# Message inputs as three F32R products of high and low parts, in place of one F32 product

## The chip, the cores and the metric

The kernel runs on one core of one Trainium2 chip. The metric is the device time of one execution, in microseconds; several executions are measured and their median is given. A profile is one execution of its own.

## What is computed

32 graphs of 256 nodes, 128 features each, go through two residual layers. The second is where the change lies:

```python
h = jnp.maximum(_layernorm(x), 0.0)
x = x + _L1_gnn_ref(h, ...)

def _L1_gnn_ref(x, mask, w_se, b_se, ..., w_msg, b_msg, ...):
    ...
    s = x @ w_se.T + b_se                      # 3 features a node
    sq = jnp.sum(s * s, axis=-1)
    dist = sq[:, :, None] + sq[:, None, :] - 2.0 * einsum('bnd,bmd->bnm', s, s)
    A = jnp.exp(-dist) * mask
    msg = jax.nn.relu(x @ w_msg.T + b_msg)     # 128 a node
    x_nmp = jnp.einsum('bnm,bmd->bnd', A, msg)
    ...
```

Beside it stand two convolutions over the nodes (1 tap and 17 taps) and a GRU-like gate of three parts, fed by both. `w_msg` and `w_se` have the same input, so the kernel computes both in one product: 128 + 3 = 131 columns, the *message inputs*.

## The kernel before

The 32 graphs are worked in 16 pairs; a pair has 4 tiles of 128 nodes. In a loop over pairs (`sweep`, four steps unrolled) all engines work on different stages of neighbouring pairs; the order of the instructions on each engine is written out by hand, and engines hand over through semaphores. A pair's normalised rows are turned by TensorE into `hT` (features on the partitions, 512 nodes along the columns), which exists three times: `hT` in F32 (ScalarE, L910), `hT_hi` rounded to F32R (L904) and `hT_lo`, the rest, also F32R (VectorE, `split_h`, L992).

Most of TensorE's work is done in this split form: `product` (L326 to L331) makes one product of three F32R products, high by high, low by high, and high by low, summed in PSUM. Weights are split the same way in the prologue, into `w_hi` and `w_lo`, whose column ranges (`W1`, `WHH`, `WIH`, and others) are laid out at the top of `build_program`. A few products are plain F32: the aggregations (L342, L494), the projection of the first layer (L352) and the message inputs (L376).

`message_inputs` (L372) waits for `hT` and, for each of the pair's 4 tiles, multiplies the tile of `hT` (stationary) by `wms`, the 131 columns of `front` (moving), into two PSUM banks. Its signal `msg_done` releases VectorE: `distance_operands` (L1009 and on), later `message_bias` (L1088). In a step TensorE runs `first_conv` of the pair, `message_inputs`, the next pair's `aggregate`, part of a long convolution (L401 or L459), and so on (L573 to L650). In the hand-written prologue the first two message blocks stand at L528 and L555.

`front` holds the 128 columns of the first convolution's weights and the 131 of the message inputs. It is loaded once (SP queue, L297); ScalarE copies its first 128 columns into `w_hi` (L805), and VectorE makes the same columns of `w_lo` (L1149), which TensorE waits for ahead of the first `first_conv` (L531).

Of the kernel before, what the change touches and what calls it, by code (L numbers as in the profile page):

```python
# [26 lines left out]
P = 128  # L27
# [5 lines left out]
F32 = mybir.dt.float32  # L33
F32R = mybir.dt.float32r
ACT = mybir.ActivationFunctionType
# [16 lines left out]
def build_program(nc, x, adj, small_in, front_in, taps_in, gates_in, y):  # L52
# [5 lines left out]
    COLS = 2 * N  # L58
    MS = front_in.shape[1] - P
    FEATS = MS - P  # L60
    LAG = 2
    LAST = PAIRS - 1

    W1 = 0
    WHH = W1 + P
    WIH = WHH + 3 * P
    W2 = WIH + 6 * P
    OWN = W2
# [10 lines left out]

    K_ONE = 3 * FEATS  # L80
    K_SQ = K_ONE + 2
    K_RIGHT = 32

    with ExitStack() as ctx:
        def sb(name, shape, dt=F32):
            return ctx.enter_context(nc.sbuf_tensor(name, shape, dt))

        def sem(name):
            return ctx.enter_context(nc.semaphore(name))
# [9 lines left out]
        ps_ms = psum[:, 4:6, :]  # L99
# [4 lines left out]

        ps_ghn_last, ps_r_last, ps_z_last = bank[2], bank[1], (bank[0], bank[6])

        ps_ms_tiles = ps_ms[:, :, 0:2 * MS].rearrange("p b (t c) -> p b t c", t=2)

# [3 lines left out]
        def part_of(stretch, k, count=1):  # L114
            return stretch[:, k * COLS:(k + count) * COLS]

        taps = stretch_a[:, 0:(TAPS + 2) * P].rearrange("p (k o) -> p k o", o=P)
        own_f = stretch_a[:, (TAPS + 2) * P:].rearrange("p (f k o) -> p f k o", f=2, o=P)
        gates_f = sb("gates_f", [P, W2 - WHH])
        front = sb("front", [P, P + MS])  # L120
        w1_f, wms = front[:, 0:P], front[:, P:P + MS]

        w_hi = sb("w_hi", [P, WEND], F32R)
        w_lo = sb("w_lo", [P, WEND], F32R)
        small = sb("small", [P, 3 * P + 14 + FEATS])
        w0, rows = small[:, 0:P], small[:, P:3 * P].rearrange("p (r d) -> p r d", r=2)
# [33 lines left out]
        hT = sb("hT", [P, 4, COLS])  # L160
        hT_hi = sb("hT_hi", [P, 4, COLS], F32R)
        hT_lo = sb("hT_lo", [P, 4, COLS], F32R)
# [9 lines left out]
        shared = part_of(stretch_b, 4).rearrange("p (r c) -> p r c", r=2)  # L172
        feats = sb("feats", [P, TILES, FEATS])
        feats_sq = sb("feats_sq", [P, TILES, FEATS])
        norm_sq = sb("norm_sq", [P, TILES])
# [22 lines left out]

        small_loaded, front_loaded, taps_loaded, gates_loaded = sem("small_loaded"), sem("front_loaded"), sem("taps_loaded"), sem("gates_loaded")
        pool_prep, dve_prep, ident_ready, consts_ready = sem("pool_prep"), sem("dve_prep"), sem("ident_ready"), sem("consts_ready")  # L200
        taps_padded, own_f_ready = sem("taps_padded"), sem("own_f_ready")
        plain_hi, own_hi, rest_hi, vectors_ready = sem("plain_hi"), sem("own_hi"), sem("rest_hi"), sem("vectors_ready")
        w1_lo_ready, own_lo, rest_lo, gates_lo = sem("w1_lo_ready"), sem("own_lo"), sem("rest_lo"), sem("gates_lo")
        gates_hi, own_turned, rest_turned, neg_ready, plain_lo = sem("gates_hi"), sem("own_turned"), sem("rest_turned"), sem("neg_ready"), sem("plain_lo")
# [13 lines left out]
        hT_hi_ready, hT_ready, c1_hi_ready, c1_ready = sem("hT_hi_ready"), sem("hT_ready"), sem("c1_hi_ready"), sem("c1_ready")  # L218
# [15 lines left out]
        rstd1_ready, shift1_ready, hT_lo_ready, c1_lo_ready = sem("rstd1_ready"), sem("shift1_ready"), sem("hT_lo_ready"), sem("c1_lo_ready")  # L234
# [14 lines left out]
        def sweep(eng, step):  # L249
# [4 lines left out]
            with eng.Fori(4, 1 + steady, 4) as i:  # L254
                for d in range(4):
                    step(i + d, d)
            for h in range(4 + steady, PAIRS + LAG - 1):
                step(h, h % 4)

        def exists(n):  # L260

            return not isinstance(n, int) or 0 <= n < PAIRS
# [14 lines left out]
        @block.sync  # L277
        def _(sp):
            def load(n, q):
                for b in range(2):  # L280
                    sp.dma_start(ADJ[q][:, b], adj_pairs[n, :, b]).then_inc(adj_loaded[q][b], 16)
                sp.dma_start(X[q][:], x_pairs[n]).then_inc(x_loaded[q], 16)

            def reload(n, q):
                sp.wait_ge(h0_ready, 2 * (n - 1))
                sp.wait_ge(xb_ready, n - 1)
                load(n, q)

            for q in range(2):
                sp.sem_inc(y_stored[q], 16)  # L290
            for b in range(2):
                sp.dma_start(ADJ[0][:, b], adj_pairs[0, :, b]).then_inc(adj_loaded[0][b], 16)
            sp.dma_start(X[1][:], x_pairs[1]).then_inc(x_loaded[1], 16)
            for b in range(2):
                sp.dma_start(ADJ[1][:, b], adj_pairs[1, :, b]).then_inc(adj_loaded[1][b], 16)
            sp.dma_start(taps[:, 1:TAPS + 1, :].rearrange("p k o -> p (k o)"), taps_in).then_inc(taps_loaded, 16)
            sp.dma_start(front[:], front_in).then_inc(front_loaded, 16)  # L297
            reload(2, 0)
            sp.dma_start(gates_f[:], gates_in).then_inc(gates_loaded, 16)
            reload(3, 1)  # L300

            def step(h, d):
                if exists(h + 2):
                    reload(h + 2, d % 2)
                if exists(h - 3):
                    q = (d + 1) % 2
                    sp.wait_ge(out_ready, h - 2)
                    sp.dma_start(y_pairs[h - 3], OUT[q][:]).then_inc(y_stored[q], 16)

            sweep(sp, step)  # L310
            sp.wait_ge(out_ready, LAST)
            sp.dma_start(y_pairs[LAST - 1], OUT[1 - LAST % 2][:]).then_inc(y_stored[1 - LAST % 2], 16)
            for b in range(2):
                t = slice(b * NT, (b + 1) * NT)
                sp.wait_ge(out_ready, PAIRS + b)
                sp.dma_start(y_pairs[LAST][:, t, :], OUT[LAST % 2][:, t, :]).then_inc(y_stored[LAST % 2], 16)
            for q in range(2):
                sp.wait_ge(y_stored[q], 16 * (PAIRS // 2 + 1 + (q == LAST % 2)))
# [3 lines left out]
        def _(pe):  # L322
# [48 lines left out]

            def message_inputs(n, d):  # L372

                pe.wait_ge(hT_ready, n + 1)
                for t in range(TILES):
                    last = pe.matmul(ps_ms_tiles[:, t // 2, t % 2, :], hT[:, d, t * P:(t + 1) * P], wms,  # L376
                                     start=True, stop=True)
                last.then_inc(msg_done, 1)

            c1_parts, sums_parts = (c1_hi, c1_lo), (sums_hi, sums_lo)  # L380
# [142 lines left out]
            own_weights(1, bank[4])  # L523
            pe.wait_ge(own_lo, 1)
            own_weights(4, bank[2])
            pe.wait_ge(front_loaded, 16)
            pe.wait_ge(own_lo, 3)
            message_inputs(0, 0)  # L528
            pe.wait_ge(hT_lo_ready, 1)
            transpose_h(1)  # L530
            pe.wait_ge(w1_lo_ready, 1)  # L531
            pe.wait_ge(consts_ready, 16)
            pe.wait_ge(own_lo, 4)
            first_conv(0, 0)
# [38 lines left out]
            def step(h, d):  # L573
# [48 lines left out]
                if exists(n):  # L622
                    if exists(h + 1):
                        pe.wait_ge(x1_ready, h + 2)
                    if is_first(n):
                        pe.wait_ge(gates_lo, 1)
                    product(ps_ghn, weight(WHH + g), hp, True, True).then_inc(ghn_done, 1)
                    if exists(h - 3):
# [3 lines left out]
                    pe.wait_ge(nmp_lo_ready, n + 1)  # L632
                    product(ps_r, weight(WHH + r), hp, True, False)
                    product(ps_r, weight(WIH + 3 * P + r), mp, False, False)
# [6 lines left out]
                if exists(n):  # L641
                    if exists(h + 1):
                        pe.wait_ge(hT_lo_ready, h + 2)
                    product(ps_z, weight(WHH + z), hp, True, False)
                    product(ps_z, weight(WIH + 3 * P + z), mp, False, False).then_inc(nmp_used, 1)
# [8 lines left out]
            def last_gates():  # L654
# [4 lines left out]
                cp, mp = (xc_hi[:], xc_lo[:]), (nmp_hi[q][:], nmp_lo[q][:])  # L659
                product(ps_ghn_last, weight(WHH + g), hp, True, True).then_inc(ghn_done, 1)  # L660
                product(ps_r_last, weight(WHH + r), hp, True, False)
# [38 lines left out]
        def _(act):  # L700
# [101 lines left out]
                           ACT.Copy).then_inc(rest_hi, 1)  # L802
            copy_u(0, ps_u, uT_early)
            act.wait_ge(front_loaded, 16)
            act.activation(w_hi[:, W1:WHH], w1_f, ACT.Copy).then_inc(plain_hi, 1)  # L805
            act.wait_ge(u_done, 1)
            relu_h0(1, 1)
            copy_adj(2, 2, graphs=(0,))
# [127 lines left out]
            for b in range(2):  # L936
                c = slice(b * N, (b + 1) * N)
# [3 lines left out]
            for b in range(2):  # L941
                c = slice(b * N, (b + 1) * N)
# [6 lines left out]
        def _(dve):  # L949
# [50 lines left out]

            left_right_hi = both_sides(0, K_RIGHT + FEATS, (FEATS, 2), (1, FEATS))
            left_right_lo = both_sides(2 * FEATS, K_RIGHT - 2 * FEATS, (1, FEATS))
            left_right_sq_hi, left_right_sq_lo = (both_sides(K_SQ + k, K_RIGHT - 2) for k in range(2))
# [39 lines left out]
                dve.memset(taps[:, at, :], 0.0).then_inc(taps_padded, 1)  # L1043
            for at in (0, HALF + 1):
                dve.memset(own_f[:, :, at, :], 0.0).then_inc(taps_padded, 1)
            dve.wait_ge(dve_prep, 2)
            dve.memset(k_node[:, :, K_ONE:K_ONE + 2].bitcast(F32), 1.0).then_inc(consts_ready, 1)
            dve.memset(k_node[:, :, K_RIGHT + K_SQ:K_RIGHT + K_SQ + 2].bitcast(F32), 1.0).then_inc(consts_ready, 1)
# [80 lines left out]
            def combine_rows(n):  # L1129
# [16 lines left out]
            residual0(0, 0, 0)  # L1146
            measure_rows(0, 0)
            dve.wait_ge(plain_hi, 1)
            dve.tensor_tensor(w_lo[:, W1:WHH], w1_f, w_hi[:, W1:WHH].bitcast(F32),  # L1149
                              ALU.subtract).then_inc(w1_lo_ready, 1)  # L1150
            combine_rows(0)
            measure_x(2, 0)
# [133 lines left out]
            for b in range(2):  # L1286
                c = slice(b * N, (b + 1) * N)
                dve.tensor_tensor(n_in[:, c], ps_gin[:, c], rg[:, c], ALU.add).then_inc(n_in_ready, 1)
            finish(LAST - 1, 1 - LAST % 2, (LAST - 1) % 4)
            for b in range(2):  # L1290
                c = slice(b * N, (b + 1) * N)
# [6 lines left out]
            for b in range(2):  # L1298
                t = slice(b * NT, (b + 1) * NT)
# [185 lines left out]
```

## Time and profile before

| | |
|---|---|
| runs shown | 378.0, 378.79, 379.97 us |
| median | 378.79 us |
| the profiled execution's own time | 377.94 us |
| its span, first to last instruction | 376.2 us |
| TensorE busy | 369.6 us (98%) |
| VectorE, ScalarE, GpSimd busy | 275.9, 257.3, 162.2 us |

PE is TensorE's matmul side and PEld its weight loads, which run beside matmuls; DVE is VectorE, ACT ScalarE, POOL GpSimd, SP the queue that issues most transfers. A record of an instruction has a start and a duration; the durations of matmuls overlap, as they are pipelined, so what a matmul costs is read from the spacing of starts and not from its duration. L376 is line 376 of the kernel.

### The profile page before, as it was taken

The page shows a single profiled execution, that of the slowest core. Times are in us where ns is not written, and L with a number is a line of the kernel's source. Part 1 is how long each engine was busy: PE and PEld are TensorE (multiplying, and loading weights), DVE is VectorE, ACT ScalarE, POOL GpSimd, SP SyncE. Part 2 cuts the span into 40 slices and gives each one's busy share as a digit, 9 for nine tenths or more (in the row PEclk, how much of TensorE's full clock was granted, in tenths as well). Part 3 has the DMA queues.
Part 4 walks back from the last instruction along what each step waited for, and adds up shares of the span by engine and source line. Part 5 has one row for each costly group of instructions (what it writes and reads, how often), then busy time and mean ns, then how long its engine had stood idle before and what let it go on. Part 6 is the DMA issues. An engine that isn't in the chain of part 4 may idle for free.

```text
span 376.2 us, 7104 instructions
## 1 busy us (share of the span) xinstructions
PE 369.6 (98%) x2355; PEld 334.0 (89%) x2355; DVE 275.9 (73%) x784; ACT 257.3 (68%) x584; POOL 162.2 (43%) x191
## 2 busy tenths in 40 slices
PE   8999999999999999999999999999999999999997
PEld 8767889898998989898998989899998989888986
DVE  5778758586885779586795879587795869366675
ACT  4788886768695876768696776858597776562342
POOL 3567656355352546345351556345361555131000
PEclk9999999999999999999999999999999999999999
DMA  8612010030120303020020303020020000000001
GB/s 299 219 37 84 2 52 35 0 108 7 42 73 2 112 2 116 0 84 30 28 84 0 112 0 112 0 77 34 22 92 0 30 0 30 0 30 0 30 0 56
DMA packets 9963, 19.16 MB, mean 51 GB/s; under 512 B 1104, under 2 KB 1616, under 8 KB 9808
## 3 DMA queue, kind: packets, MB, share of 16 engines
q1 hardware_dynamic: 9648, 18.36, 14.1%
q10 hardware_dynamic: 288, 0.47, 0.4%
q8 instruction: 14, 0.23, 0.2%
q14 instruction: 13, 0.11, 0.1%
HBM read 14.62 MB, written 4.19 MB: 50 GB/s over the span
## 4 chain that ended last, share of the span: by engine, by line
PE 92%; ACT 3%; DVE 1%; DMA 1%; POOL 1%; issue 1%; SPq 0%; ACTq 0%; POOLq 0%; DVEq 0%
PE psum L459 16%; PE psum L401 15%; PE psum L330 10%; PE psum L331 10%; PE psum L329 10%; PE psum L342 7%; PE psum L494 7%; PE psum L352 4%; PE psum L376 3%; PE psum L484 2%; PE psum L358 2%; PE psum L364 2%; PE psum L418 1%; PE psum L419 1%; DMA ADJ<-in_adj 1%; PE psum L474 1%
## 5 line engine op out<-in xcount | busy, mean ns | idle before, releaser
L1355 POOL TENSOR_TENSOR c_lo<-c,c_hi 128x512 fp32r<-128x512 f32 x16 | 24.9, 1555 | 84.0 <-DVE k_node L1025 84.0
L1311 POOL TENSOR_TENSOR roots<-powers,minus_half 128x8 f32<-128x8 f32 x16 | 26.3, 1645 | 44.2 <-ACT adjT L713 43.1
L1084 DVE TENSOR_TENSOR nmp_lo<-psum,nmp_hi 128x512 fp32r<-128x512 f32 x16 | 11.1, 691 | 32.8 <-ACT nmp_hi L794 32.8
L1363 POOL TENSOR_TENSOR sums_lo<-sums,sums_hi 128x650 fp32r<-128x650 f32 x16 | 23.5, 1472 | 23.3 <-ACT sums_hi L744 23.3
L770 ACT ACTIVATE kL<-psum 32x256 fp32r<-32x256 f32 x32 | 12.0, 375 | 29.1 <-PE psum L474 28.6
L342 PE MATMUL psum<-adjT,h 128*128 128x256 f32 x128 | 30.8, 380 | 0.9 <-ACT h L719 0.9
L494 PE MATMUL psum<-kern,msg 128*128 128x256 f32 x128 | 30.2, 379 | 0.0
L1075 DVE TENSOR_TENSOR kern<-kern,adjT 128x512 f32<-128x512 f32 x32 | 23.4, 772 | 9.1 <-ACT kern L780 4.9
L459 PE MATMUL psum<-sums_hi,w_lo 128*128 128x256 f32 x168 | 29.7, 288 | 0.0
L329 PE MATMUL psum<-hT_hi,w_hi 128*128 128x512 f32 (+1 forms) x65 | 29.3, 450 | 0.0
L459 PE MATMUL psum<-sums_lo,w_hi 128*128 128x256 f32 x168 | 28.6, 288 | 0.0
L713 ACT ACTIVATE adjT<-ADJ 128x256 f32<-128x256 f32 x64 | 25.7, 406 | 3.7 <-POOL roots L1311 1.9
L459 PE MATMUL psum<-sums_hi,w_hi 128*128 128x256 f32 x168 | 28.2, 292 | 0.0
L719 ACT ACTIVATE h<-X,shift,scale 128x128 f32<-128x128 f32 x64 | 26.5, 482 | 2.3 <-POOL shift L1317 2.3
L494 PEld LDWEIGHTS psum<-kern,msg 128*128 128x128 f32 x128 | 24.1, 189 | 3.8
L401 PE MATMUL psum<-c_hi,w_hi 128*128 128x256 f32 x160 | 26.0, 302 | 0.7 <-ACT c_hi L757 0.7
L342 PEld LDWEIGHTS psum<-adjT,h 128*128 128x128 f32 x128 | 23.1, 190 | 4.0 <-ACT adjT L713 1.1
L794 ACT ACTIVATE nmp_hi<-psum 128x512 fp32r<-128x512 f32 x16 | 9.5, 597 | 24.1 <-PE psum L331 24.1
L331 PE MATMUL psum<-hT_lo,w_hi 128*128 128x512 f32 (+1 forms) x65 | 25.6, 394 | 0.0
L330 PE MATMUL psum<-hT_hi,w_lo 128*128 128x512 f32 (+1 forms) x65 | 25.6, 393 | 0.0
L1326 POOL TENSOR_TENSOR rstd<-power,minus_half 128x4 f32<-128x4 f32 x16 | 16.3, 1018 | 19.3 <-DVE power L968 19.3
L459 PEld LDWEIGHTS psum<-sums_hi,w_hi 128*128 128x128 f32 x168 | 23.5, 189 | 0.7 <-issue 0.3
(181 smaller groups left out, 1093.4 us busy)
## 6 DMA issues: line engine op xcount, KB each, us to landing
ADJ<-in_adj SPq DMA_DIRECT2D x32, 256.0 KB, 3.3
X<-in_x SPq DMA_DIRECT2D x15, 256.0 KB, 3.5
out_y<-stretch_a SPq DMA_DIRECT2D x15, 256.0 KB, 2.1
stretch_a<-in_taps SPq DMA_DIRECT2D x1, 1088.0 KB, 7.9
gates_f<-in_gates SPq DMA_DIRECT2D x1, 576.0 KB, 4.9
X<-in_x ACTq DMA_DIRECT2D x1, 256.0 KB, 2.6
out_y<-stretch_a SPq DMA_DIRECT2D x2, 128.0 KB, 1.8
small<-in_small ACTq DMA_DIRECT2D x1, 200.5 KB, 3.7
```

The lines of the kernel that those rows point to most:

```text
L329: pe.matmul(out, lh, rh, start=first, stop=False)
L330: pe.matmul(out, ll, rh, start=False, stop=False)
L331: return pe.matmul(out, lh, rl, start=False, stop=last)
L342: last = pe.matmul(out[:, b * N:(b + 1) * N], h0[:, b * NT + mt, :], adjT[d][:, b, mt, :], start=mt == 0, stop=mt == NT - 1)
L401: last = pe.matmul(ps_own[p][:, z * N:(z + 1) * N].rearrange("p (g j) -> p g j", g=4), w(w_lo if part == 1 else w_hi, OWN + ((z * 2 + p) * ...
L459: last = pe.matmul(out.rearrange("p (g j) -> p g j", g=4), w(w_lo if part == 1 else w_hi, at + t * P), sums_parts[part == 2][:, signal, :, ...
L494: last = pe.matmul(ps_nmp[:, b * N:(b + 1) * N], msg[:, b * NT + mt, :], edges[:, b, mt, :], start=mt == 0, stop=mt == NT - 1)
L713: act.activation(adjT[d][:, b, mt, :], ADJ[q][:, b, mt, :], ACT.Copy, accum_out=powers0[:, 1, t:t + 1]).then_inc(adjT_copied, 1)
L719: last = act.activation(h0[:, t, :], X[q][:, t, :], ACT.Relu, scale=scale0[:, t:t + 1], bias=shift0[:, t:t + 1])
L1311: pool.tensor_tensor(roots0[q][:], powers0[:], minus_half[:], ALU.pow).then_inc(roots0_ready, 1)
L1355: pool.tensor_tensor(c1_lo[:, :, 2 * q:2 * q + 2, 2:2 + QPH], c1[q][:, :, C1PAD:C1PAD + N].rearrange("p b (j f) -> p f b j", f=4), c1_hi[: ...
L1363: pool.tensor_tensor(sums_lo[:, :, 2 * q:2 * q + 2, 1:SROW], sums[:, :, :, 0:SROW - 1], sums_hi[:, :, 2 * q:2 * q + 2, 1:SROW].bitcast(F32 ...
```

## The change

The weights of the message inputs get columns of their own in `w_hi` and `w_lo`, 132 wide (131 and one column of zeros). `message_inputs` makes three F32R products per tile in place of one F32 product and waits for the high and the low part of `hT` in place of `hT` itself. ScalarE's copy and VectorE's subtraction take 260 columns in place of 128; VectorE sets the added column to zero and signals it, and ScalarE waits for that. In the prologue TensorE waits for the low part of the weights ahead of the first message block.

```diff
+    MSW = MS + MS % 2
...
     W1 = 0
-    WHH = W1 + P
+    WMS = W1 + P
+    WHH = WMS + MSW
...
-        ps_ms_tiles = ps_ms[:, :, 0:2 * MS].rearrange("p b (t c) -> p b t c", t=2)
+        ps_ms_tiles = ps_ms[:, :, 0:2 * MSW].rearrange("p b (t c) -> p b t c", t=2)
...
-        front = sb("front", [P, P + MS])
-        w1_f, wms = front[:, 0:P], front[:, P:P + MS]
+        front = sb("front", [P, P + MSW])
...
-            sp.dma_start(front[:], front_in).then_inc(front_loaded, 16)
+            sp.dma_start(front[:, 0:P + MS], front_in).then_inc(front_loaded, 16)
...
             def message_inputs(n, d):
-                pe.wait_ge(hT_ready, n + 1)
+                pe.wait_ge(hT_hi_ready, n + 1)
+                pe.wait_ge(hT_lo_ready, n + 1)
                 for t in range(TILES):
-                    last = pe.matmul(ps_ms_tiles[:, t // 2, t % 2, :], hT[:, d, t * P:(t + 1) * P], wms,
-                                     start=True, stop=True)
+                    c = slice(t * P, (t + 1) * P)
+                    out = ps_ms_tiles[:, t // 2, t % 2, :]
+                    pe.matmul(out, hT_hi[:, d, c], w_hi[:, WMS:WMS + MSW], start=True, stop=False)
+                    pe.matmul(out, hT_hi[:, d, c], w_lo[:, WMS:WMS + MSW], start=False, stop=False)
+                    last = pe.matmul(out, hT_lo[:, d, c], w_hi[:, WMS:WMS + MSW], start=False, stop=True)
                 last.then_inc(msg_done, 1)
...
-            pe.wait_ge(front_loaded, 16)
+            pe.wait_ge(w1_lo_ready, 1)
             pe.wait_ge(own_lo, 3)
             message_inputs(0, 0)
             pe.wait_ge(hT_lo_ready, 1)
             transpose_h(1)
-            pe.wait_ge(w1_lo_ready, 1)
...
             act.wait_ge(front_loaded, 16)
-            act.activation(w_hi[:, W1:WHH], w1_f, ACT.Copy).then_inc(plain_hi, 1)
+            act.wait_ge(front_padded, 1)
+            act.activation(w_hi[:, W1:WMS + MSW], front[:], ACT.Copy).then_inc(plain_hi, 1)
...
+            dve.memset(front[:, P + MS:P + MSW], 0.0).then_inc(front_padded, 1)
...
             dve.wait_ge(plain_hi, 1)
-            dve.tensor_tensor(w_lo[:, W1:WHH], w1_f, w_hi[:, W1:WHH].bitcast(F32),
+            dve.tensor_tensor(w_lo[:, W1:WMS + MSW], front[:], w_hi[:, W1:WMS + MSW].bitcast(F32),
                               ALU.subtract).then_inc(w1_lo_ready, 1)
```

## Rows read from the trace of the kernel before

**Rows 1.** The page's busy time, share of the span and instructions of each engine

```profile
PE 369.6 (98%) x2355; PEld 334.0 (89%) x2355; DVE 275.9 (73%) x784; ACT 257.3 (68%) x584; POOL 162.2 (43%) x191
```

**Rows 2.** Windows, 50 to 331 us: length, busy per engine, clock, DMA

```profile
50.00:331.00 281.00, 281.00 (x1814) 257.39 (x1813) 212.26 (x598) 202.32 (x458) 128.30 (x144) 1.00 0.13 43
```

**Rows 3.** Chain of waits, one steady step: start, us, what

```profile
138.77 0.23 PE psum L331
139.01 0.89 PE psum L376 x8
139.90 1.73 PE psum L342 x8
```

**Rows 4.** Line 376, the message inputs: duration ns min/median/max, first and last start

```profile
L376 PEld LDWEIGHTS psum<-front,hT x128: 186/190/192, 28.2 to 331.3; 128*128 128x128 f32 x128
L376 PE MATMUL psum<-front,hT x128: 272/275/275, 28.3 to 331.4; 128*128 128x131 f32 x128
```

**Rows 5.** Timeline of PE around one message block: start us, us, what

```profile
157.52 0.40 PE L329 MATMUL psum<-xc_hi,w_hi 128*128 128x512 f32 x1
...
160.32 1.05 PE L376 MATMUL psum<-front,hT 128*128 128x131 f32 x8
161.21 1.89 PE L342 MATMUL psum<-adjT,h 128*128 128x256 f32 x8
```

**Rows 6.** Line 484, the kernel matrix, F32R: as rows 4

```profile
L484 PEld LDWEIGHTS psum<-kR,kL x64: 186/188/192, 36.8 to 337.5; 128*128 128x128 f32 x64
L484 PE MATMUL psum<-kR,kL x64: 274/282/357, 36.8 to 337.6; 128*128 128x256 f32 x64
```

**Rows 7.** Chain of waits: F32R of 256 columns, F32 of 128 columns

```profile
83.60 3.65 PE psum L401 x30
...
143.16 0.89 PE psum L352 x8
```

**Rows 8.** Timeline of weight loads after a wait: first load, first two together

```profile
36.76 0.19 PEld L484 LDWEIGHTS psum<-kR,kL 128*128 128x128 f32 x1 [0.57 <-DVE msg L1088]
36.76 0.30 PEld L484 LDWEIGHTS psum<-kR,kL 128*128 128x128 f32 x2 [0.57 <-DVE msg L1088]
42.85 0.14 PEld L358 LDWEIGHTS psum<-ident,xn 128*128 128x128 f32 x1 [0.39 <-issue]
42.85 0.20 PEld L358 LDWEIGHTS psum<-ident,xn 128*128 128x128 f32 x2 [0.39 <-issue]
```

**Rows 9.** Chain of waits in the prologue

```profile
28.48 0.89 PE psum L376 x8
...
36.27 1.04 DVE RES L985 x4
...
41.09 1.66 ACT xn L786 x4
```

**Rows 10.** Timeline of PE at the second and the last message block

```profile
40.41 1.05 PE L376 MATMUL psum<-front,hT 128*128 128x131 f32 x8
...
42.88 0.63 PE L358 MATMUL psum<-ident,xn 128*128 128x128 f32 x4 [0.21 <-ACT xn L786]
...
330.67 1.05 PE L376 MATMUL psum<-front,hT 128*128 128x131 f32 x8
...
332.45 0.99 PE L401 MATMUL psum<-c_hi,w_hi 128*128 128x256 f32 x6 [0.74 <-ACT c_hi L757]
```

**Rows 11.** Timeline of VectorE and ScalarE in the prologue: start us, us, what

```profile
7.13 0.87 DVE L953 BATCH_NORM_STATS2 stats<-X 128x6 f32<-128x128 f32 x4 [1.89 <-DMA X<-in_x]
...
14.23 0.30 ACT L805 ACTIVATE w_hi<-front 128x128 fp32r<-128x128 f32 x1
...
17.92 0.27 DVE L1149 TENSOR_TENSOR w_lo<-front,w_hi 128x128 fp32r<-128x128 f32 x1
...
17.99 1.16 ACT L810 ACTIVATE w_hi<-gates_f 128x1152 fp32r<-128x1152 f32 x1 [1.13 <-DMA gates_f<-in_gates]
...
22.04 1.13 DVE L985 SCALAR_TENSOR_TENSOR RES<-psum,roots,msg 128x128 f32<-128x128 f32 x4 [1.45 <-PE psum L352]
```

**Rows 12.** Timeline of VectorE behind the message block of rows 5

```profile
162.76 0.16 DVE L1009 TENSOR_TENSOR feats<-psum,small 128x12 f32<-128x12 f32 x1
```

More of the change, by code:

```diff
@@ L200, in build_program @@
         pool_prep, dve_prep, ident_ready, consts_ready = sem("pool_prep"), sem("dve_prep"), sem("ident_ready"), sem("consts_ready")
-        taps_padded, own_f_ready = sem("taps_padded"), sem("own_f_ready")
+        taps_padded, own_f_ready, front_padded = sem("taps_padded"), sem("own_f_ready"), sem("front_padded")
         plain_hi, own_hi, rest_hi, vectors_ready = sem("plain_hi"), sem("own_hi"), sem("rest_hi"), sem("vectors_ready")
```

## The prediction

> **What bounds the kernel now.** I read the page's busy table first: TensorE (PE) is busy for 98% of the span [rows 1]. The windows say where, and at what clock: from 50 to 331 us PE is busy for the whole 281.00 us, at a granted clock of 1.00, the higher of its two levels, 2.4 GHz [rows 2]. So what PE idles lies outside that stretch. The chain of waits within it is PE alone, one block of products handing over to the next, and the message inputs are one link: 8 records, 0.89 us [rows 3]. In the steady part whatever the PE stream gains or loses therefore moves the end by as much, and the question is how fast PE gets through one message block before and after.
>
> **What the block costs now.** One pair of graphs has four tiles, each one F32 product of 131 columns. 16 pairs make 64 products, and the trace has 128 matmul records and 128 weight loads of that line: an F32 product is two of each [rows 4]. In the timeline the block runs from its first matmul to the first of the aggregation behind it, 160.32 to 161.21 us: 0.89 us for 8 records, 111 ns each [rows 5].
>
> **What it costs after.** Three F32R products per tile are 12 per pair. The products of the kernel matrix are F32R, 4 per pair, and have 64 records for 16 pairs: one record and one weight load each [rows 6]. So 8 records become 12, and the price of one is the open term, as no F32R product here has fewer than 256 columns. Two things run in one record: the moving columns pass, and beside them the next weights load.
>
> The columns alone would be cheap. F32R products of 512 columns follow each other in 2.80/12 = 233 ns (157.52 to 160.32 us [rows 5]), those of 256 columns in 3.65/30 = 122 ns [rows 7]. The line through both is 0.436 ns a column, so 122 - 124 x 0.436 = 68 ns at 132 columns, and 132 x 0.436 = 58 ns with nothing fixed.
>
> The weight load does not shrink with the moving columns: it is 128 columns wide before and after. Its price shows where PE had waited and two loads follow each other at once: the first alone took 0.19 us, the two together 0.30, so the second load ended 0.11 us behind the first, 107 ns at the least if the first took its median of 188 [rows 6, 8]. That this is the load's own price and not the way such rows are recorded is shown by the transposes, where the second load ended 0.06 us behind the first, 0.20 against 0.14 [rows 8]. F32 products of 128 columns are no faster than those of 131 either, 0.89 us for 8 as well [rows 7]. At 132 columns the load is thus longer than the 58 to 68 ns of moving, and I take 111 ns a record, the spacing that PE shows for narrow F32 products, whose loads are as long (190 ns against 188 [rows 4, 6]). The ends: 107 ns from below, and 122 ns from above, if what a product of 256 columns costs sticks to a narrow one as well.
>
> A block then takes 12 x 0.111 = 1.335 us in place of 0.89: **+0.445 us** (0.394 to 0.574).
>
> **Where it counts.** Of 16 blocks, 13 (pairs 2 to 14) lie in the stretch without idle: 13 x 0.445 = 5.79. The first block, at 28.48 us, is on the chain, which goes on over VectorE and ScalarE to the normalised rows of 41.09 [rows 9]: +0.445. The second, at 40.41, runs while ScalarE still normalises, and PE then idles 0.21 us for it [rows 10]: 0.445 - 0.21 = +0.235. The last, at 330.67, stands ahead of a 0.74 us wait for a copy of the first convolution's result [rows 10], which swallows it: 0, and +0.445 if that wait were gone. **Sum +6.5 us** (5.7 to 8.4).
>
> **What costs nothing.** The block's new waits, for both parts of the transposed rows, are those that the first convolution ahead of it in the loop already makes; the wait that it drops ends before these. In the prologue the wait for the low part of the weights moves ahead of the first block, with the second transpose and the first convolution queued behind it. That part is made at 17.92 us [rows 11] and PE comes to it at 28.48 [rows 9], ten microseconds later. ScalarE's copy of the weights grows from 128 to 260 columns: between nothing more than its 0.30 us and twice that. What is queued behind it is the second pair's relu and some copies, and then ScalarE waits 1.13 us for a load [rows 11], which takes up the rest. VectorE's subtraction likewise grows by 0 to 0.28 us, and VectorE then idles 1.45 us ahead of the second residual [rows 11]. The extra memset of one column stands ahead of a 1.89 us wait of VectorE for a load, and ScalarE, which now waits for it, comes to its copy at 14.23 [rows 11]. The weights' own transfer keeps its place in the queue and its bytes. I take 0 for all of this; if a cover failed it would be 0.3 us, once. In the loop the block ends at 160.32 + 1.05 = 161.37, and VectorE starts on the features at 162.76, 1.4 us later [rows 5, 12], so a block that is 0.45 us longer makes nobody late behind it. The F32 copy of the rows stays, as VectorE and PE still read it.
>
> **Sum.** The profiled execution took 377.94 us (its span of 376.2 and 1.7 around it): 384.4. The median shown, 378.79, stands 0.85 higher, so for a median I forecast **385.3 us**. With the bounds of the term, the cover of 0.3 and the spread of the runs shown (0.8 below the median, 1.2 above) its own range is 383.7 to 388.7.
>
> **Rivals.** *The columns bound, not the load* (not slower). If loads beside 132 moving columns go faster than rows 8 show, a record takes 68 ns: 12 x 0.068 - 0.89 = -0.07 a block, over some 14.5 blocks -1.1 us, 377.7; at 58 ns -2.8, 376.0. It decides below 74 ns a record, where 12 equal the 8 of now. For it: F32R at 512 and 256 columns goes by columns [rows 5, 7]. Against it: 0.11 us between loads that nothing else held up [rows 8]. The Trainium skill, in "FP8 and Floating Point Precision" (TensorE Precision Notes), counts true FP32 as four passes through the array; by that three single passes would save a quarter of the 0.89 us, 3.2 us in all. The Trainium skill's "TensorE: Matmul & The Clock Gate" (Weight-path perf modes) has a fast weight load, on for 128 weights of any type but FP32, that would let the columns bound; here the F32R loads last as long as the F32 ones, 188 against 190 ns [rows 4, 6], so the trace shows no sign of it.
>
> *One load serves two products.* The first two products of a tile have the same stationary tile. If the second load fell away, a tile would be two products of 68 ns, and then the third, behind which the next tile loads for 111: 247 ns, 0.99 a block, +0.10, over 14.5 blocks +1.4: 380.2. Against it: every matmul record shown has its load [rows 4, 6].
>
> *Narrow F32R products are dear.* Nothing here excludes that one costs as much as a whole F32 product, 222 ns: 12 x 0.222 - 0.89 = +1.78 a block; 13 of them 23.1, the first 1.78, the second 1.57, the last 1.04 beyond its 0.74 wait: +27.5, 406.3. For it only that no row shows a narrow one; against it, that 256 columns take 122 ns.
>
> **Numbers.** 0.5%, about what a measurement of this kernel can tell from no change, is 1.9 us. Load-bound as forecast 0.74; one load for two 0.08; columns bound 0.07; dear 0.11. The first two make 0.82, so the range is 379.5 to 388.7. Slower by over 0.5%: 0.74 + 0.11 = 0.85. Within 0.5%: 0.08 and 0.04 of the columns case, 0.12. Faster: the lower edge of that case, 0.03.
>
> **What would show it.** Right: the message line with 192 matmul records and 192 loads, spaced 107 to 122 ns; a link of some 1.33 us in the chain; PE without idle from 50 us on; the wait ahead of the last pair's convolution shrunk from 0.74 to about 0.3 us. Wrong: loads well under 107 ns apart, 128 of them in place of 192, records far over 122 ns, or new idle of PE behind the block.

## The result, and the profile after

The changed kernel takes 384.27 us (median of 4 runs, 383.97 to 384.44), the kernel before 378.39 beside it: 5.88 us more, a ratio of 1.0148 (95% interval 1.0132 to 1.0164). The forecast was 385.3. The profiled execution has a span of 382.6 us.

The busy table and the window of the steady stretch show that nothing but PE's stream has grown: PE is as dense as before, and the other engines do what they did [rows 1, 2].

```profile
PE 375.8 (98%) x2419; PEld 341.0 (89%) x2419; DVE 275.6 (72%) x785; ACT 257.7 (67%) x584; POOL 162.1 (42%) x191
```

```profile
50.00:337.00 287.00, 286.95 (x1872) 264.17 (x1873) 211.72 (x597) 203.68 (x463) 128.90 (x144) 1.00 0.13 42
```

64 more records than the 2355 of before, 64 more loads: 12 records a block in place of 8. The rows of the three lines that took the place of L376 (duration ns min/median/max, first and last start) say the same, 64 each, each with its own load [rows 4]:

```profile
L380 PEld LDWEIGHTS psum<-w_hi,hT_hi x64: 186/192/193, 29.3 to 338.1; 128*128 128x128 f32 x64
L380 PE MATMUL psum<-w_hi,hT_hi x64: 222/273/319, 29.3 to 338.1; 128*128 128x132 f32 x64
...
L381 PEld LDWEIGHTS psum<-w_lo,hT_hi x64: 187/192/192, 29.4 to 338.2; 128*128 128x128 f32 x64
...
L382 PEld LDWEIGHTS psum<-w_hi,hT_lo x64: 190/192/192, 29.5 to 338.3; 128*128 128x128 f32 x64
```

The timeline of the weight loads in one steady block (start, duration) is the row to learn from, beside [rows 8]:

```profile
163.52 0.19 PEld L380 LDWEIGHTS psum<-w_hi,hT_hi 128*128 128x128 f32 x1
163.75 0.19 PEld L381 LDWEIGHTS psum<-w_lo,hT_hi 128*128 128x128 f32 x1
163.85 0.19 PEld L382 LDWEIGHTS psum<-w_hi,hT_lo 128*128 128x128 f32 x1
163.97 0.19 PEld L380 LDWEIGHTS psum<-w_hi,hT_hi 128*128 128x128 f32 x1
164.08 0.19 PEld L381 LDWEIGHTS psum<-w_lo,hT_hi 128*128 128x128 f32 x1
...
164.86 0.19 PEld L382 LDWEIGHTS psum<-w_hi,hT_lo 128*128 128x128 f32 x1
164.97 0.19 PEld L343 LDWEIGHTS psum<-adjT,h 128*128 128x128 f32 x1
```

From the block's second load to the aggregation's first, 11 loads take 1.22 us, 111 ns each. The block's matmuls follow the loads at the same spacing (from PE's timeline):

```profile
163.74 0.22 PE L380 MATMUL psum<-w_hi,hT_hi 128*128 128x132 f32 x1
163.80 0.28 PE L381 MATMUL psum<-w_lo,hT_hi 128*128 128x132 f32 x1
163.91 0.28 PE L382 MATMUL psum<-w_hi,hT_lo 128*128 128x132 f32 x1
...
164.92 0.28 PE L382 MATMUL psum<-w_hi,hT_lo 128*128 128x132 f32 x1
165.03 0.43 PE L343 MATMUL psum<-adjT,h 128*128 128x256 f32 x1
```

Measured as in [rows 5], from its first matmul to the next block's first, the block takes 1.29 us. That understates it. The first record's load was done under the product ahead of it (163.52 + 0.19 = 163.71), so the second record starts 0.06 us behind the first, when its own load, begun at 163.75, still runs. The last load that the stream waits for is the aggregation's own, begun at 164.97, and its price appears one record later: the aggregation's first record lasts 0.43 us, where before it lasted 0.38.

```profile
161.21 0.38 PE L342 MATMUL psum<-adjT,h 128*128 128x256 f32 x1
```

A spacing of starts at the edge of a group is no price; the loads' spacing is.

### The profile page after: what moved, and what is told of

The parts are those of the page before. It is cut to its first block, busy times and chain, and to the rows that moved or that the text cites. A ratio compares the mean times of both kernels' runs of the same rounds, so it can differ in the third digit from the quotient of the medians.

```text
span 382.6 us, 7235 instructions
## 1 busy us (share of the span) xinstructions
PE 375.8 (98%) x2419; PEld 341.0 (89%) x2419; DVE 275.6 (72%) x785; ACT 257.7 (67%) x584; POOL 162.1 (42%) x191
## 4 chain that ended last, share of the span: by engine, by line
PE 92%; ACT 3%; DMA 3%; issue 1%; DVE 1%; POOL 0%; SPq 0%; POOLq 0%; DVEq 0%; ACTq 0%
PE psum L464 16%; PE psum L406 15%; PE psum L331 9%; PE psum L332 9%; PE psum L330 9%; PE psum L499 7%; PE psum L343 6%; PE psum L353 3%; PE psum L489 2%; PE psum L359 2%; PE psum L382 2%; PE psum L381 2%; PE psum L365 2%; DMA gates_f<-in_gates 2%; PE psum L380 2%; DMA ADJ<-in_adj 1%
## 5 line engine op out<-in xcount | busy, mean ns | idle before, releaser
L464 PE MATMUL psum<-sums_hi,w_lo 128*128 128x256 f32 x168 | 29.8, 288 | 0.0
L464 PE MATMUL psum<-sums_lo,w_hi 128*128 128x256 f32 x168 | 28.7, 289 | 0.0
L464 PE MATMUL psum<-sums_hi,w_hi 128*128 128x256 f32 x168 | 28.1, 292 | 0.0
L406 PE MATMUL psum<-c_hi,w_hi 128*128 128x256 f32 x160 | 25.9, 301 | 0.4 <-ACT c_hi L761 0.4
L464 PEld LDWEIGHTS psum<-sums_hi,w_hi 128*128 128x128 f32 x168 | 23.5, 189 | 0.6 <-issue 0.2
```

The source lines that it names most:

```text
L406: last = pe.matmul(ps_own[p][:, z * N:(z + 1) * N].rearrange("p (g j) -> p g j", g=4), w(w_lo if part == 1 else w_hi, OWN + ((z * 2 + p) * ...
L464: last = pe.matmul(out.rearrange("p (g j) -> p g j", g=4), w(w_lo if part == 1 else w_hi, at + t * P), sums_parts[part == 2][:, signal, :, ...
```

## The experiments

In all of them the clearest measure is not the median but the steady stretch of the profile: the time from the first matmul of pair 2's message block to that of pair 15's, 13 steps. In the traces of before and of the changed kernel these rows of PE's timeline give 330.67 - 52.17 = 278.50 us and 337.18 - 53.78 = 283.40:

```profile
52.17 0.38 PE L376 MATMUL psum<-front,hT 128*128 128x131 f32 x2
```

```profile
53.78 0.22 PE L380 MATMUL psum<-w_hi,hT_hi 128*128 128x132 f32 x1
...
337.18 0.22 PE L380 MATMUL psum<-w_hi,hT_hi 128*128 128x132 f32 x1
```

So the 13 steps got longer by 4.90 us, where the prediction had 5.79. In every trace used below the granted clock of this stretch is 1.00. The experiments ask what a record's price is, and where the other 0.9 went. The same stretch in every kernel (each ratio is to runs of the kernel before on the same chip, whose medians lie from 378.39 to 378.56):

| kernel | records a block | 13 steps, us | median, us | ratio to before (95%) |
|---|---|---|---|---|
| before | 8 (F32) | 278.50 | 378.39 | 1 |
| changed | 12 | 283.40 | 384.27 | 1.0148 (1.0132 to 1.0164) |
| before, room of 528 bytes | 8 (F32) | 277.83 | 377.75 | 0.9975 (0.9964 to 0.9985) |
| before, room of 16 bytes | 8 (F32) | 277.79 | 377.99 | 0.9988 (0.9978 to 0.9998) |
| before, room of 512 bytes | 8 (F32) | 278.43 | 378.38 | 0.9999 (0.9990 to 1.0008) |
| changed, weights at the end | 12 | 284.44 | 385.24 | 1.0171 (1.0157 to 1.0185) |
| changed, 256 columns | 12 | 284.61 | 385.36 | 1.0171 (1.0155 to 1.0186) |
| changed, 66 columns | 12 | 283.41 | 383.65 | 1.0139 (1.0122 to 1.0156) |
| changed, two products | 8 | 277.79 | 377.70 | 0.9984 (0.9973 to 0.9995) |
| changed, 12 half loads more | 24 | 293.71 | 395.95 | 1.0465 (1.0435 to 1.0495) |
| changed, one product | 4 | 274.54 | 374.73 | 0.9897 (0.9881 to 0.9913) |
| before, 66 columns | 8 (F32) | 278.48 | 378.29 | 1.0003 (0.9990 to 1.0015) |

### Is it the load or the columns?

**256 columns.**

```diff
-                    pe.matmul(out, hT_hi[:, d, c], w_hi[:, WMS:WMS + MSW], start=True, stop=False)
+                    pe.matmul(out, hT_hi[:, d, c], w_hi[:, WMS + MSW - N:WMS + MSW], start=True, stop=False)
...
```

> The changed kernel with 256 moving columns a product (W1's last 124 columns are multiplied as well and their results left unread). Theory L (the weight load sets the price of a narrow record): a record goes from 112 to about 122 ns, what F32R products of 256 columns take elsewhere, +0.12 us a block over 14.5 blocks: +1.8 us, about 386.1. Theory C (narrow records pay by the column): a record goes from 112 to about 217 ns, +1.26 us a block, +18 us: about 402.

Measured: 385.36, and 284.61 - 283.40 = 1.21 us more over 156 records, 8 ns each. The loads stand 0.12 us apart (timeline of the weight loads, one block):

```profile
164.19 0.19 PEld L381 LDWEIGHTS psum<-w_lo,hT_hi 128*128 128x128 f32 x1
164.31 0.19 PEld L382 LDWEIGHTS psum<-w_hi,hT_lo 128*128 128x128 f32 x1
164.43 0.19 PEld L380 LDWEIGHTS psum<-w_hi,hT_hi 128*128 128x128 f32 x1
```

Nearly twice the columns cost 7% more a record. Theory L holds (it had 122 ns a record and 386.1), theory C is out by 16 us.

**66 columns.**

```diff
-                    out = ps_ms_tiles[:, t // 2, t % 2, :]
+                    out = ps_ms_tiles[:, t // 2, t % 2, MSW // 2:MSW]
...
```

> The changed kernel with the moving side cut to the last 66 of 132 columns; the first 66 message columns are left out. Theory L (the weight load sets the price): nothing moves, 112 ns between loads, 384.3. Theory C (price by the column): a record falls by at least 66 x 0.436 = 29 ns, -0.35 us a block over 14.5 blocks, -5 us: 379 or less.

Measured: 283.41 us over the 13 steps against 283.40. Half the columns give nothing back there; that the median, 383.65, is 0.6 us under the changed kernel's is not in these steps.

**Half loads.** The same moving columns, but a narrower load:

```diff
+                for t in range(TILES):
+                    c = slice(t * P, t * P + P // 2)
+                    out = ps_ms_tiles[0:P // 2, t // 2, t % 2, :]
+                    pe.matmul(out, hT_hi[:, d, c], w_hi[:, WMS:WMS + MSW], start=True, stop=False)
...
```

> The changed kernel with 12 more products a block ahead of its own: the same ones with only the first 64 of each tile's 128 nodes as stationary columns, written to the same place and then overwritten. Theory L (the load sets the price, and by its width): each of the 12 added records costs half a load, 56 to 68 ns, whichever of load and 132 moving columns is longer: +0.67 to +0.82 us a block, over 14.5 blocks +9.7 to +11.9 us, 394 to 396. Rival (a fixed price of a narrow F32R record, whatever its load): 112 ns each, +1.34 a block, +19.5 us, 404.

Measured: 395.95 (two executions, 395.23 and 396.67), and 293.71 - 283.40 = 10.31 us for 156 added records, 66 ns each. In the timeline of the loads those of 64 columns follow each other 0.06 us apart, and the full ones behind them 0.11:

```profile
168.24 0.13 PEld L381 LDWEIGHTS psum<-w_lo,hT_hi 128*64 128x64 f32 x1
168.30 0.14 PEld L382 LDWEIGHTS psum<-w_hi,hT_lo 128*64 128x64 f32 x1
168.37 0.13 PEld L380 LDWEIGHTS psum<-w_hi,hT_hi 128*64 128x64 f32 x1
...
168.87 0.14 PEld L382 LDWEIGHTS psum<-w_hi,hT_lo 128*64 128x64 f32 x1
168.93 0.19 PEld L386 LDWEIGHTS psum<-w_hi,hT_hi 128*128 128x128 f32 x1
169.04 0.19 PEld L387 LDWEIGHTS psum<-w_lo,hT_hi 128*128 128x128 f32 x1
169.15 0.19 PEld L388 LDWEIGHTS psum<-w_hi,hT_lo 128*128 128x128 f32 x1
```

This is the experiment that settles it: with 132 F32R columns moving in both groups, the price follows the width of the load, and a record of 132 moving columns can pass in 63 ns (168.24 to 168.87 in ten steps) when its load lets it. So there is no fixed price of a narrow F32R record. A load of half the columns also means half as many output partitions, and no run parts the two; that it is the load rests on the 0.11 us between full loads that nothing else held up [rows 8].

**F32 with 66 columns.** Whether the form of before is held by its loads too:

```diff
-                    last = pe.matmul(ps_ms_tiles[:, t // 2, t % 2, :], hT[:, d, t * P:(t + 1) * P], wms,
+                    last = pe.matmul(ps_ms_tiles[:, t // 2, t % 2, 65:MS], hT[:, d, t * P:(t + 1) * P], wms[:, 65:MS],
```

> The kernel before with its F32 product cut to the last 66 of 131 columns; the first 65 message columns are left out. If F32's records are bound by their loads as well (theory L), the block stays at 0.89 us for 8 records and the time at 378.4. If F32 pays by the column, a record of 66 columns takes about 58 ns, the block 0.47, and the time falls by 14.5 x 0.42 = 6 us to about 372.4.

Measured: 378.29, no change. In the chain of waits of this kernel the block is a link of 0.84 us in place of 0.89, and the aggregation behind it 1.78 in place of 1.73, the same shift across the group's edge as above [rows 3]:

```profile
160.84 0.84 PE psum L376 x8
161.68 1.78 PE psum L342 x8
```

At these widths both forms are counted in loads: two for an F32 product, three for the split one.

### Records in place of time

**Two products.**

```diff
-                    pe.matmul(out, hT_hi[:, d, c], w_lo[:, WMS:WMS + MSW], start=False, stop=False)
```

> The changed kernel without the middle product, high by low: the low part of the weights is left out of the message inputs. 8 records a block in place of 12. If the price is one weight load a record (theory L), the block falls by 4 x 112 = 0.45 us to what the F32 block takes, and the time to that of the kernel before, about 378.1. If the added time sat elsewhere (waits of the prologue, a slower neighbour), part of it would stay: 380 or more.

Measured: 377.70, and 283.40 - 277.79 = 5.61 us less for 52 records: 108 ns each. The time is that of the kernel before and a little under it, so nothing of the added time sits elsewhere. The "little under" is the subject of the next part.

**One product.**

```diff
-                    pe.matmul(out, hT_hi[:, d, c], w_hi[:, WMS:WMS + MSW], start=True, stop=False)
-                    pe.matmul(out, hT_hi[:, d, c], w_lo[:, WMS:WMS + MSW], start=False, stop=False)
-                    last = pe.matmul(out, hT_lo[:, d, c], w_hi[:, WMS:WMS + MSW], start=False, stop=True)
+                    last = pe.matmul(out, hT_hi[:, d, c], w_hi[:, WMS:WMS + MSW], start=True, stop=True)
```

> The changed kernel with the high by high product alone: both low parts are left out of the message inputs, which then carry F32R's precision only. 4 records a block in place of 12. Theory L (a weight load a record): 8 x 0.111 = 0.89 us a block less; at the 0.86 us a step that the step of the room-only run against the changed kernel gives for 8 records, 13 steps make 11.1 and the first two blocks 1.2: 384.2 - 12.3, about 371.9, below the kernel before. If another engine becomes the bound once PE's step is shorter, part of it is lost to waits of PE in the steady stretch: 374 or more.

Measured: 374.73, below both kernels, but 2.8 us above the 371.9 of theory L. The last four records gave 277.79 - 274.54 = 3.25 us over 13 steps, 62 ns each in place of 108. The timeline of one step shows the handover that had been covered:

```profile
160.70 0.69 DVE L1278 TENSOR_TENSOR stretch_a<-psum,stretch_a 128x512 f32<-128x512 f32 x1
160.81 0.64 PEld L380 LDWEIGHTS psum<-w_hi,hT_hi 128*128 128x128 f32 x4
161.04 0.56 PE L380 MATMUL psum<-w_hi,hT_hi 128*128 128x132 f32 x4
...
161.61 0.19 PEld L343 LDWEIGHTS psum<-adjT,h 128*128 128x128 f32 x1 [0.16 <-issue]
```

The aggregation's first load now comes after an idle of 0.16 us, put down to issue. The aggregation writes the bank that VectorE's sum at L1278 reads, and the program has it wait for that sum, which ends at 160.70 + 0.69 = 161.39; the load starts 0.22 us behind that end. With 8 or 12 records that wait ends while the block still runs; with 4 it does not. The 12 steps that have this wait (pair 2's has none) agree: the aggregation's first load starts 0.22 to 0.27 us behind the end of that sum in eight of them and 0.05 us in four, and 0.17 to 0.38 us behind the block's last load, where with two products it is 0.11. Together that is 2.1 us, most of the 5.61 - 3.25 = 2.36 us by which these four records gave less than the four before them. The other work that the aggregation waits for (L715, L721 and L988 of this kernel) had ended over 4 us earlier each time. No run took the wait away. So part of the gain is lost to a wait of PE, and 374.73 is a time of the expectation's second case; but no other engine has become the bound, as PE is still busy for 274.82 of the 276.00 us from 54 to 330.

This form is faster than both kernels, but it is another computation: the message inputs carry the precision of one F32R product. The split forms that keep both low parts all took longer than the kernel before.

### Where the 0.9 us went: the place of the weights

In the changed kernel the products of 512 columns had become a little faster. The 12 products that stand ahead of the message block take 163.74 - 160.99 = 2.75 us, where before they took 2.80 [rows 5]:

```profile
160.99 0.39 PE L330 MATMUL psum<-xc_hi,w_hi 128*128 128x512 f32 x1
...
163.74 0.22 PE L380 MATMUL psum<-w_hi,hT_hi 128*128 128x132 f32 x1
```

The change doesn't touch them, but it moves the weights behind W1 by 132 columns, 528 bytes a partition, in `w_hi` and in `w_lo`, and the later buffers with them. As `w_lo` stands behind `w_hi` in the program's order, its weights and the buffers behind both move by twice that.

**Room of 528 bytes**, in the kernel before, with nothing in it:

```diff
-    WHH = W1 + P
+    WHH = W1 + P + MS + MS % 2
...
-        front = sb("front", [P, P + MS])
+        front_room = sb("front", [P, P + MS + MS % 2])
+        front = front_room[:, 0:P + MS]
...
```

> The kernel before, with 132 unused columns behind W1 in both weight tensors, so that all later weights and all later buffers stand where the changed kernel has them; the computation is that of before. Theory A (place): the changed kernel's 512-column products followed each other in 229 to 233 ns on average where those of before took 233 to 235, because the operands moved; then it is so here too, some 60 ns a step less over 14 steps, -0.9 us: about 377.5. Theory B (chance of one execution): they stay at 234 ns and the time at 378.4.

Measured: 377.75, and 0.67 us less over the 13 steps. The same 12 products take 160.75 - 157.98 = 2.77 us (PE's timeline):

```profile
157.98 0.39 PE L330 MATMUL psum<-xc_hi,w_hi 128*128 128x512 f32 x1
...
160.75 1.05 PE L377 MATMUL psum<-front,hT 128*128 128x131 f32 x8
```

Theory A holds: the place alone is worth 0.7 us, and the interval of the ratio, 0.9964 to 0.9985, leaves 1 out.

**Weights at the end.**

```diff
-    WMS = W1 + P
-    WHH = WMS + MSW
+    WHH = W1 + P
...
+    WMS = WEND
+    WALL = WMS + MSW
...
```

> The changed kernel with the message weights behind all others, so that the gates' weights stand where they stood before; ScalarE's copy and VectorE's subtraction become two each. Theory A (the weights' place): the 512-column products are back at 234 ns, +0.9 us on the changed kernel, about 385.1. Theory B: they stay as they are in the changed kernel or do not matter, 384.3. The message block itself is 12 records with 112 ns between loads in both.

Measured: 385.24, 1.04 us more over 13 steps than in the changed kernel. The time is what theory A gave. The 12 products ahead of the block are back at 2.79 us of 2.80 (164.18 - 161.39):

```profile
161.39 0.40 PE L331 MATMUL psum<-xc_hi,w_hi 128*128 128x512 f32 x1
...
164.18 0.22 PE L381 MATMUL psum<-w_hi,hT_hi 128*128 128x132 f32 x1
```

Their weights went back by 528 bytes and their moving operands stayed where the change has put them, so for these it is the weights' place that counts. It is not quite the place of before: `w_hi`, now wider by the 132 columns at its end, still pushes `w_lo` 528 bytes on. Added up from the starts of PE's records, 0.47 of the 1.04 us are in the products of 512 columns and 0.49 in the two long convolutions (L406 and L464 of the changed kernel).

**Room of 16 and of 512 bytes**, to ask which offset it is (each edit against the kernel with room of 528 bytes):

```diff
-    WHH = W1 + P + MS + MS % 2
+    WHH = W1 + P + 4
```

```diff
-    WHH = W1 + P + MS + MS % 2
+    WHH = W1 + P + 128
```

> As the run with room only, but with 4 unused columns (16 bytes a partition) behind W1 in place of 132 (528 bytes, which is 512 and 16). If the offset of the weights within a 512-byte stretch is what made the 512-column products faster there, 16 bytes do it as well: about 231 ns on average for the gates' products and 377.8 us. If a larger distance is needed, they stay at 234 ns and 378.5 us.

> As the run with room only, but with 128 unused columns (512 bytes a partition). If the offset within a 512-byte stretch counts, this is the place of the kernel before again: 234 ns and 378.5 us. If moving everything behind by about half a KB is what counts, 231 ns and 377.8 us.

Measured: 16 bytes give 277.79 us over 13 steps, as 528 do, and 512 bytes 278.43, as the kernel before. The 512-column products of the 13 steps start 231.8 ns apart on average at 16 and at 528 bytes, 233.5 at 512 and in the kernel before. So it is the offset within 512 bytes or a part of that, not the distance. In time 16 bytes are only just told from before (0.9978 to 0.9998) and 512 bytes not at all. Which part of 512 it is, and why the place matters to PE at all, stays open.

## Why the prediction was right, and where it missed

- *PE bounds, and the steady part passes on what the block gains or loses.* Right: PE is busy for 286.95 of 287.00 us, and removing records gave their time back down to 8 a block.
- *12 records and 12 loads a block.* Right: 64 of each for each of three lines. The rival of one load for two products is out.
- *A record costs its weight load, 111 ns.* Right. 111 ns lie between loads, and by the 13 steps a record costs (283.40 - 277.83)/52 = 107 ns against the kernel with the same places, or 108 ns by the run with two products. The term of 13 x 0.445 = 5.79 us measured 5.57. Added up within the two traces of before and of the change, from the starts of PE's records, the 13 blocks with the aggregations behind them went from 31.87 to 37.56 us, 5.69 more, and all other products together took 0.79 less: that is the 4.90.
- *The columns bound, or narrow products are dear.* Both out: 66, 132 and 256 columns cost the same within 8 ns, and half loads 66 ns. The Trainium skill's fast weight load ("TensorE: Matmul & The Clock Gate", Weight-path perf modes) for types other than FP32 is in no F32R row of these traces: the loads of 128 columns last 186 to 193 ns and stand 111 apart. The four passes of true FP32 in "FP8 and Floating Point Precision" (TensorE Precision Notes) of the Trainium skill do not set the time here either: the F32 product with half its columns took as long, in 8 records a block, two for each product. At 256 columns the trace agrees better with four: the aggregation's F32 products take 1.73/4 = 0.43 us each [rows 3], 3.5 times the 0.122 of an F32R product [rows 7].
- *The first two blocks, +0.68 us.* From the first block's start to pair 2's it was 52.17 - 28.32 = 23.85 us before and 53.78 - 29.30 = 24.48 after: +0.63.
- *The last block, nothing.* Right: the wait behind it shrank from 0.74 us [rows 10] to 0.38, and from its start to the end of the span it is 45.5 us before and 45.4 after.

```profile
338.36 0.28 PE L382 MATMUL psum<-w_hi,hT_lo 128*128 128x132 f32 x1
339.02 0.39 PE L406 MATMUL psum<-c_hi,w_hi 128*128 128x256 f32 x1 [0.38 <-ACT c_hi L761]
```

- *What costs nothing.* Here a step missed. The list went through waits, copies and transfers and left out that the weights behind W1 move: that was worth -0.67 us over the 13 steps in the kernel with room only, and is most of why the median rose by 5.88 and not by 6.5.
- *The prologue, 0.* In the profiled execution the first block starts 0.98 us later than in that of before. Its chain of waits goes over a load of the gates' weights that ends at 13.30 + 6.10 = 19.40 us, which the chain of before does not:

```profile
13.30 6.10 DMA gates_f<-in_gates
```

That is not laid to the change. At full clock the other runs with the changed prologue have the first block at 28.29 to 29.34 us, and those with the prologue's work of before at 28.32 to 29.04 (one product, granted 0.95 of the clock in its first 13 us, had it at 30.40). And two products, with the changed prologue, have the median of the room of 528 bytes without it, 377.70 and 377.75. Why that load ends late in some executions was not followed. The later start is also why the spans agree so well with the sum, 0.98 + 0.63 + 4.90 - 0.1 = 6.4 us: two misses that cancel there, and that the medians tell apart. Without the 0.98 these terms give 5.4 of the 5.88 us of the medians; the rest is not followed, and the four runs of before lie 2.1 us apart. Of the 1.03 us between the forecast and the result, 0.40 are the kernel before, whose median was 378.79 in the runs shown and is 378.39 with one more.

## What to carry to other kernels

Count a stream of narrow products in weight loads, not in columns or passes: here 128 stationary columns cost 111 ns a record at 66 as at 132 moving columns, so splitting a product into three pays only where the moving side is wide enough to cover the load. By an estimate from these traces 256 columns are: an F32 product there is two records of 1.73/8 = 0.216 us [rows 3], 0.43 in all, and three F32R products would take 3 x 0.122 = 0.37 [rows 7]. No run made that change. Take the price from loads that nothing held up, and check it with the spacing of loads, not of matmuls. And when a change adds columns in the middle of a buffer, the products that it doesn't touch move too: make the same move alone before the difference is put down to the change.

## What the runs showed of the hardware

A shift of the gates' weights in `w_hi` by 16 or 528 bytes a partition, with twice that behind it, made the 13 steps 0.7 us shorter, while 512 bytes made no difference beyond 0.07; the 12 products of 512 columns ahead of a block went from 2.80 to 2.77 us. F32R records of 132 columns pass in 63 ns behind loads of 64 columns and in 111 behind loads of 128. And F32 products, at 66 as at 131 columns, take the time of their two loads.
